# Linear attention: feature products from the seventh of each batch on take turns in four PSUM banks

## The diff under test

From feature 6 of each batch on, the features use four banks in the order wide 2, wide 3, ring, ring; a product waits for the read of the one four before it. Features 0 to 5 stay on the ring's two banks. The transposes of the next batch wait for the read of feature 12, no longer for that of feature 14. In batch 0 the wait for two reads of folded weights moves from feature 8 to feature 6. ScalarE reads from the bank that was written.

```diff
+        FOUR_BANKS = 6
+
+        def feature_bank(par, k):
+
+            return wide_bank[2 + k % 2] if k >= FOUR_BANKS and k % 4 >= 2 else ring[(par + 1 + k) % 2]
+
+        def bank_reads(t, k):
+
+            slot = feature_slot(t, k)
+            return slot if k == 0 else slot - 1 if k < FOUR_BANKS else slot - 3
+
...
                 pe.wait_ge(xn_ready, t + 1)
                 slot = SLOTS * t
                 if t > 0:
-                    pe.wait_ge(ring_read, slot - 1)
+                    pe.wait_ge(ring_read, slot - 3)
...
             def features(t, par, ks):
                 for k in ks:
-                    slot = feature_slot(t, k)
-                    bank = ring[(par + 1 + k) % 2]
-                    if t == 0 and k % 8 == 0:
-                        weights.wait_read(pe, 6 + k // 4)
-                        weights.wait_read(pe, 7 + k // 4)
-                    pe.wait_ge(ring_read, slot if k == 0 else slot - 1)
+                    bank = feature_bank(par, k)
+                    if t == 0 and k in (0, FOUR_BANKS):
+                        weights.wait_read(pe, 6 + (k > 0) * 2)
+                        weights.wait_read(pe, 7 + (k > 0) * 2)
+                    pe.wait_ge(ring_read, bank_reads(t, k))
...
-                    act.activation(dst, ring[(par + 1 + k) % 2][:, :], ACT.Relu).then_inc(ring_read, 1)
+                    act.activation(dst, feature_bank(par, k)[:, :], ACT.Relu).then_inc(ring_read, 1)
```

## The computation

```python
def _phi(t, RF):
    return jax.nn.relu(jnp.einsum('bhnd,hdr->bhnr', t, RF))
...
x = LayerNorm(x)                           # 8 batches of 512 tokens x 128
q, k, v = jnp.split(x @ W_qkv, 3, axis=-1) # 16 heads of 64 each
phi_q = _phi(q, RF)
phi_k = _phi(k, RF)
kv = jnp.einsum('bhnr,bhnd->bhrd', phi_k, v)
out = jnp.einsum('bhnr,bhrd->bhnd', phi_q, kv)
normalizer = jnp.einsum('bhnr,bhr->bhn', phi_q, phi_k.sum(axis=2))[..., None] + STAB
x = x + (out / normalizer) @ W_out + b_out
```

## Where the time went without the edit

| | |
|---|---|
| median of 3 runs | 970.48 us (969.15 to 971.28) |
| the profiled execution: its span in the trace | 967.1 us |
| TensorE matmul (PE) busy | 922.7 us, 95% |
| VectorE (DVE) / ScalarE (ACT) / GpSimd (POOL) busy | 563.7 / 541.8 / 369.1 us |
| attention stage in the trace | about 20 to 298 us |
| 165 to 200 us (one batch): PE busy | 35.00 of 35.00 us |
| 165 to 200 us: DVE / ACT / POOL busy | 17.83 / 13.18 / 9.78 us |
| 165 to 200 us: granted TensorE clock | 1.00 |

### Its profile

The page is one execution under the profiler, slowest core; times in us unless marked ns, Lnnn a source line. Parts: engine busy times, 40 slices in busy tenths (PEclk is TensorE's granted clock), DMA queues, the critical chain, the costliest instruction groups (busy, mean ns, idle before and its releaser), DMA issues.

```text
span 967.1 us, 31685 instructions
## 1 busy us (share of the span) xinstructions
PE 922.7 (95%) x11919; PEld 687.5 (71%) x11919; DVE 563.7 (58%) x2000; ACT 541.8 (56%) x1083; POOL 369.1 (38%) x386
## 2 busy tenths in 40 slices
PE   7999999999999989998999999999999999999995
PEld 6446656655679989996554584568457779999994
DVE  5235554454377573233669749777975877786114
ACT  2543253343413556555676685786578485666673
POOL 2300322412323676565132012122532164877773
PEclk9999999999999999999999999999999999999998
DMA  8844134314402332324011120111022712233346
GB/s 233 224 89 89 49 69 107 79 39 105 110 19 62 85 94 73 86 83 140 9 51 41 47 90 1 48 40 64 22 60 79 220 54 66 69 86 91 103 122 225
DMA packets 80308, 82.77 MB, mean 86 GB/s; under 512 B 12207, under 2 KB 63236, under 8 KB 79648
## 3 DMA queue, kind: packets, MB, share of 16 engines
q1 hardware_dynamic: 67056, 60.39, 23.8%
q0 software_dynamic: 10176, 19.04, 6.4%
q10 hardware_dynamic: 2928, 1.31, 0.6%
HBM read 53.96 MB, written 27.64 MB: 84 GB/s over the span
## 4 chain that ended last, share of the span: by engine, by line
PE 28%; DVE 15%; DMA 4%; issue 3%; SPq 2%; ACT 1%; POOL 1%; DVEq 0%; POOLq 0%
PE b_ring L2009 8%; PE b_g L2035 4%; PE b_ring L1479 4%; PE b_ring L1490 4%; PE b_ring L1951 3%; PE b_g L2062 3%; DVE b_kq L2429 2%; DMA b_coef<-gram_compact 2%; PE b_ring L2077 1%; DMA gram_compact<-wide 1%; SPq L1743 1%; DVE b_outT L113 1%; DVE b_coef L2340 1%; DVE late L113 1%; DVE b_prod L2337 1%
## 5 line engine op out<-in xcount | busy, mean ns | idle before, releaser
L2009 PE MATMUL b_ring<-late,b_qkT 128*128 128x512 f32 x256 | 121.1, 610 | 6.7 <-DVE b_kq L2429 6.3
L2429 DVE SCALAR_TENSOR_TENSOR b_kq<-b_exp,b_ring 128x512 f32<-128x512 f32 x128 | 82.7, 683 | 34.3 <-ACT b_exp L2166 32.4
L279 POOL DMA_INDIRECT expert_rows<-f_route_sent,f_route_place_id x64 | 63.4, 990 | 98.3 <-DVE f_route_place_id L235 50.8
L2166 ACT ACTIVATE b_exp<-b_ring 128x512 f32<-128x512 f32 x128 | 73.3, 604 | 32.0 <-PE b_ring L2009 16.9
L2009 PEld LDWEIGHTS b_ring<-late,b_qkT 128*128 128x128 f32 x256 | 45.1, 189 | 64.2 <-issue 38.3
L1137 ACT ACTIVATE phik<-a_ring 128x512 f32<-128x512 f32 x64 | 38.2, 597 | 81.4 <-PE a_ring L969 81.4
L279 POOL DMA_INDIRECT expert_rows<-g_route_sent,g_route_place_id x48 | 53.1, 1107 | 73.9 <-PE b_ring L1951 27.1
L1479 PE MATMUL a_ring<-phik 128*128 128x128 f32 x568 | 75.2, 276 | 3.1 <-issue 2.6
L1479 PE MATMUL b_ring<-b_v,b_kq 128*128 128x128 f32 x568 | 75.4, 276 | 0.8 <-issue 0.6
L1452 POOL DMA_INDIRECT expert_parts<-phiqT,a_rn_wide x59 | 60.0, 1018 | 42.0 <-PE a_ring L1479 16.6
L1490 PE MATMUL b_ring<-wide,b_v 128*128 x568 | 75.4, 276 | 0.3 <-issue 0.2
(11 more groups left out here) (369 smaller groups left out, 1852.5 us busy)
## 6 DMA issues: line engine op xcount, KB each, us to landing
a_rn_wide<-norm_compact SPq DMA_DIRECT2D x28, 512.0 KB, 8.3
wide<-in_L_ffn_W SPq DMA_DIRECT2D x32, 256.0 KB, 6.0
a_rn_wide<-expert_rows SPq DMA_DIRECT2D x71, 65.0 KB, 2.0
b_coef<-gram_compact SPq DMA_DIRECT2D x4, 1024.0 KB, 5.1
late<-expert_rows SPq DMA_DIRECT2D x56, 65.0 KB, 1.8
x<-in_L_attn_a_x SPq DMA_DIRECT2D x8, 256.0 KB, 4.2
early<-expert_parts SPq DMA_DIRECT2D x4, 512.0 KB, 8.3
gram_compact<-wide SPq DMA_DIRECT2D x32, 64.0 KB
```

Source lines behind the costliest of these rows:

```text
L279: pool.indirect_dma_start(self.rows, bass.IndirectOffsetOnAxis(self.place_id[:, k, n:n + 1], 0), self.sent[:, n, k, :], None).then_inc(sel ...
L2009: pe.matmul(ring[n % 4][:, :], w, hT[:, g % 2, half * 512:half * 512 + 512], start=True, stop=True)\
L2166: act.activation(exps[:, n % EXPS, :], ring[n % 4][:, :], ACT.Exp, bias=-1.0).then_inc(S["exp_ready"], 1)
L2429: dve.scalar_tensor_tensor(out=kq[:, p % 2, half:half + FOURS // 2, slot:slot + T * FOUR], in0=exps[:, n % EXPS, :].rearrange("p (a n) -> ...
```

## Measured

Run time stayed within half a per cent, down by 0.41%.

| | before | after |
|---|---|---|
| median of 20 runs | 969.65 us (964.95 to 971.87) | 965.87 us (961.72 to 967.98) |
| ratio, 95% interval | | 0.9959 [0.9946, 0.9971] |
| the profiled execution: span in the trace | 967.1 us | 961.5 us |
| first feature product to first expert block | 21.57 to 298.43: 276.86 us | 20.94 to 294.19: 273.25 us |
| batch 0: first feature to the transposes behind the last | 14.63 us | 14.01 us |

The kernel became faster by 0.41%, 3.8 us between the medians, 4.0 us by the ratio. The last five rows are distances of starts, read from the timeline of PE. Lines behind the change moved by ten: L969, L973, L987 and L1137 of before are L979, L983, L997 and L1147 now.

A forecast was written before the change was run, and what follows sets the result against it. TensorE was taken to bound the attention stage. Removed stalls of 3.4 us, less 0.1 us given back, left about 3.3 us to reach the end, for 967.2 us, between 965.6 and 969.3 us.

The forecast's parts named there:

- The size of one stall: Attention stage, query features through two banks: TensorE stalls about 0.10 us at every second product, starts 0.95 against 0.86 us.
- gone and not just moved: Features from 6 on: awaited read about 1.7 us older, ScalarE's read no more than 0.86 us, so the stall disappears.
- The sum: Attention stage, all batches: removed stalls of 0.5 us in batch 0, 0.5 in batch 1, 2.4 in batches 2 to 7; 3.4 us.
- The terms of batches 0 and 1: Features 6, 8, 10, 12 and 14 stall in batch 0, 0.5 us in all; batch 1 also 0.5 us.
- What is given back: Routing's transposes come 0.3 us earlier but wait for VectorE's normalization, with 0.18 us left; 0.1 us taken off.
- The way to the end: End of the attention stage and the expert blocks follow TensorE, so about 3.3 us reach the kernel's end.
- The forecast danger: Expert stage: row loads held back by GpSimd's sends make earlier blocks wait for more than was won, giving 971.5 us.

The follow-up runs named there:

- a second comparison: The unmodified changed kernel, rerun in the same rounds as the kernel with one product repeated in four batches, against the kernel before: 964.90 us against 969.75 us, ratio 0.9944.
- the kernels that only start those stages equally late: The kernel before, and four banks with the wait put back to two products: later stages start at 298.43 and 297.45 us; the latter measured 969.86 us, ratio 0.9996.

## Afterwards

### Why the prediction was right

The prediction held: 967.2 us with 965.6 to 969.3, faster with 0.77; measured 965.87 us, ratio 0.9959 [0.9946, 0.9971] to the kernel before. It was 1.3 us too high. Of that, 0.8 us is the base: it started from 970.48 us, the median of three runs, where 20 runs gave 969.65. The other 0.5 us is the gain, 3.3 forecast and 3.8 measured between the medians. Two of its terms were mis-sized.

**Main cause.** The change wins the stalls in which TensorE, between two feature products, waited for ScalarE to read out one of two PSUM banks. With the four banks kept and only the wait put back to two products the kernel took 969.86 us, ratio 0.9996 [0.9979, 1.0013], and the attention stage 276.83 us, against 276.86 before and 273.25 with the change. Nothing of the gain comes from the banks as such.

**The size of one stall.** The prediction read 0.10 us at every second product from the distances of starts, 0.95 against 0.86 us, and this held. It called the 0.86 us unblocked; in the weight loads of before, these products name ScalarE as releaser too (0.56 us idle, against 0.65), as each waits for the read two before it and keeps the pace of its neighbour. With each product made to wait for the read of the one just before, starts lay 1.81 us apart: the round trip of a 128x512 fp32 product through ScalarE. Two products fill 1.72 us of it, 0.10 short. Three fill 2.57 us: with four banks and a wait for the read three products back the stage took 273.26 us, as with four. That the stall would be gone and not just moved was right.

**The sum.** Forecast 0.5 us in batch 0, 0.5 in batch 1, 0.4 in each of six batches, 3.4 us. Measured 0.62, 0.56, 0.40 each (0.39 in the last), and 3.61 us for the stage. The terms of batches 0 and 1 were too small: they counted only the stalls ahead of features, at 0.10 each, and left out the transposes behind the last feature, which started 0.08 us late in both (36.20 - 35.69 = 0.51 us in batch 0, against the 0.43 us between two matmul instructions that wait for nothing). In batch 0 the first query feature lost 0.16 us and not 0.10 (1.88 us for a pair that needs 1.72); the extra 0.06 stood where the program also waits for two reads of folded weights, and with the old wait for ScalarE's reads kept it moved along with those two waits to feature 6.

**What is given back.** The prediction took off 0.1 us, because the routing's transposes would come 0.3 us earlier and meet a normalization that had ended only 0.12 us ahead of their weight load. This step missed: at most 0.02 us was lost. The transposes did come when the normalization had just ended, at 156.42 us, and their weight load followed it by 0.12 us, as before. But they started at 156.59 us, still 0.86 us behind the feature ahead of them. The prediction took 0.18 us, from the end of the load to the matmul's start, as all there was in hand; in the traces the distance from the load's start to the matmul's shrank from 159.55 - 159.23 = 0.32 to 156.59 - 156.54 = 0.05 us, so 0.27 us was to be had.

**The way to the end.** The prediction let all of it reach the end, and the medians agree: 3.8 us in 20 runs, 4.9 in a second comparison (ratio 0.9944 [0.9923, 0.9965]), against 3.6 in the stage. Giving stalls back shows it over a wider range: with each product waiting for the read just before it, the stage was 75.1 us longer than with the change and the end 74.6 us later, in one run. Adding work was not so clean. Four more products, 3.4 us, lengthened the stage by 3.4 us, whether in one batch or in four, but the end by 6.4 and 7.8 us; with them, TensorE idled 3.3 and 4.0 us more at two lines of the memory stage, with no releaser in the profile. The forecast danger, that the expert blocks behind would wait for their rows and cost more than was won, didn't show: behind the stage the trace has 667.3 us, against 668.7 before.

**The busy share.** The Trainium skill, page "Perfetto Trace Analysis", section "Identifying Performance Opportunities", says that a gap which repeats on the engine that should be saturated can mean too few buffers in PSUM, and that the busy share of matmuls is a poor measure of how near TensorE is to its limit. This case's trace agrees with both, though the gap stood in the distances of starts and not between matmul records: 0.10 us at every second product went away when the read waited for lay one product further back, and PE shows 35.00 of 35 us busy before and after, while weight loads went from 21.31 to 22.01 us.

### What to carry to other kernels

Read the distance of starts, not the busy time: here PE was 100% busy, and a row of features had a 5% stall in it (1.81 us for a pair that needs 1.72). Divide the round trip of a buffer through its reader by the time of one product (1.81 / 0.857 = 2.1). The next whole number, three here, is how many products back the awaited read must lie: waiting three back ended the stall, and four back added nothing. That three buffers would then be enough follows from it, but wasn't run. A test of pass-through is better made by giving the stall back than by adding work, since added instructions can change other things.

### What the runs showed that I had not expected

Eight more TensorE instructions (four products, 3.4 us) in the attention stage made the kernel 6.4 and 7.8 us longer and went with 3.3 and 4.0 us more idle time of PE without a releaser, at two lines of the memory stage over 150 us later (5.8 and 6.7 us, against 2.5 and 2.7 without them). It came with both placements of the products. It didn't come with the kernels that only start those stages equally late (2.9 and 2.7 us), nor with the one that starts them over 70 us later (1.9 us). The runs don't show what makes it.
